# Order of weight reads, Wo centring and first transposes ahead of the loop of a fused retrieval and hashed-expert kernel

**Profiler page.** The page is one execution under the profiler, slowest core; times in us unless marked ns, Lnnn a source line. Parts: engine busy times, 40 slices in busy tenths (PEclk is TensorE's granted clock), DMA queues, the critical chain, the costliest instruction groups (busy, mean ns, idle before and its releaser), DMA issues.

```text
span 1038.2 us, 17777 instructions; the slowest of 8 cores (988.8 to 1038.2 us)
## 1 busy us (share of the span) xinstructions
PE 878.7 (85%) x5871; PEld 536.2 (52%) x5871; DVE 790.2 (76%) x1090; ACT 521.1 (50%) x897; POOL 377.2 (36%) x348
## 2 busy tenths in 40 slices
PE   5956687957899988988899988888997997999974
PEld 1211333535666555655565655455665665666631
DVE  5623305487899987988799988788797997999983
ACT  0000032346667765665656665556565665675640
POOL 2413200021255443544354434343444444433421
PEclk9977698988999999999999999899999999999988
DMA  8896997257599999999999999999999999999851
GB/s 246 249 206 149 182 236 156 32 112 141 97 182 187 184 171 198 199 182 179 197 181 184 181 187 184 184 187 187 192 187 184 192 177 190 199 170 176 157 112 41
DMA packets 36602, 180.10 MB, mean 173 GB/s; under 512 B 7456, under 2 KB 7584, under 8 KB 22048
## 3 DMA queue, kind: packets, MB, share of 16 engines
q0 software_dynamic: 31184, 161.51, 84.2%
q1 hardware_dynamic: 5328, 17.46, 5.7%
HBM read 327.83 MB, written 16.78 MB: 332 GB/s over the span
## 4 chain that ended last, share of the span: by engine, by line
DMA 36%; DVE 23%; issue 19%; PE 13%; ACT 5%; POOL 2%; DVEq 1%; ACTq 0%; SPq 0%; POOLq 0%
DMA xb<-x,idx 20%; DMA ew<-ew,idx 8%; DMA xb<-x 5%; DVE work L950 5%; DVE work L992 5%; DVE work L935 4%; ACT work L677 4%; DMA out<-yb,idx 3%; DVE work L958 3%; PE E_ps L590 2%; DVE retT L972 2%; PE K_ps L428 1%; PE Q_ps L428 1%; PE O_ps L521 1%; PE Q_ps L486 1%
## 5 line engine op out<-in xcount | busy, mean ns | idle before, releaser
L590 PE MATMUL E_ps<-ew,xnT 128*128 128x512 bf16 x1024 | 248.1, 395 | 44.1 <-DMA ew<-ew,idx 43.2
L671 ACT ACTIVATE work<-work 128x1024 f32<-128x1024 f32 x64 | 67.8, 1059 | 255.5 <-DVE work L992 255.5
L590 PEld LDWEIGHTS E_ps<-ew,xnT 128*128 128x128 bf16 x1024 | 101.6, 101 | 165.0 <-issue 68.2
L950 DVE TENSOR_TENSOR_SCAN work<-mask,work 128x1024 f32<-128x1024 bf16 x64 | 146.7, 2292 | 4.6
L342 POOL DMA_INDIRECT ew<-ew,idx x64 | 94.2, 1472 | 151.6 <-PE E_ps L590 101.0
L356 POOL DMA_INDIRECT out<-yb,idx x64 | 72.8, 1137 | 176.1 <-DVE yb L1026 170.3
L521 PE MATMUL O_ps<-wo_sb,retT 128*128 128x512 bf16 x512 | 123.1, 384 | 10.0 <-DVE yb L1014 9.8
L563 PE MATMUL K_ps<-xnT,wck_sb 128*128 128x256 bf16 x1024 | 129.0, 282 | 1.3 <-ACT work L644 1.3
L563 PE MATMUL Q_ps<-xnT,wcq_sb 128*128 128x256 bf16 x1024 | 125.9, 277 | 0.0
L652 ACT ACTIVATE work<-work,psc 128x256 f32<-128x256 f32 x256 | 116.4, 502 | 12.7 <-ACT work L644 1.1
L563 PE MATMUL V_ps<-xnT,wv_sb 128*128 128x256 bf16 x1024 | 122.6, 273 | 0.0
(11 more groups left out here) (163 smaller groups left out, 1093.7 us busy)
## 6 DMA issues: line engine op xcount, KB each, us to landing
xb<-x SPq DMA_DIRECT2D x32, 512.0 KB, 7.1
ew<-wo POOLq DMA_DIRECT2D x6, 512.0 KB, 31.4
ew<-wkp POOLq DMA_DIRECT2D x2, 1024.0 KB, 16.5
wcq_sb<-wk POOLq DMA_DIRECT2D x4, 512.0 KB, 30.7
ew<-wqp POOLq DMA_DIRECT2D x2, 1024.0 KB, 13.9
work<-wq POOLq DMA_DIRECT2D x4, 512.0 KB, 22.2
wv_sb<-wv POOLq DMA_DIRECT2D x1, 2048.0 KB, 49.9
ew<-ew,idx POOLq DMA_INDIRECT x128
```

The costliest lines, as they stand in the source:

```text
L590: i = t.matmul(E_ps[:, :], xnT_of(hc // 4, j, h), ew[q][:, j * 512:(j + 1) * 512], start=(q < 4 and j == 0), stop=(q >= 4 and j == NJ - 1))
L671: s.activation(out=u_b, in_=w1, func=AF.Abs).then_inc(a_abs, 1)
L950: at_a = own.inc(v.tensor_tensor_scan(out=w1, data0=mask[:], data1=w1, initial=0.0, op0=ALU.mult, op1=ALU.add))
```

**Old kernel.**

| what | number |
|---|---|
| median time | 1039.55 us |
| time of the profiled execution | 1040.13 us |
| its span, slowest core (core 6) | 1038.2 us |
| spans of the 8 cores | 988.8 to 1038.2 us |
| PE busy | 878.7 us (85%) |
| DVE busy | 790.2 us (76%) |
| ACT busy | 521.1 us (50%) |
| POOL busy | 377.2 us (36%) |
| software queue q0, packets' time as a share of 16 engines' span | 84.2%, 161.51 MB |
| HBM read | 327.83 MB |

**Reference program.**

```python
xn = layernorm(x)                                  # per row of 1024, no gain, eps 1e-5
# recurrent part
key, value, query = xn @ Wk.T + bk, xn @ Wv.T + bv, xn @ Wq.T + bq
kp = tanh(key   @ Wkp.T + bkp) * phase_scale
qp = tanh(query @ Wqp.T + bqp) * phase_scale
mr = cumsum_in_chunks_of_64(value * cos(kp))
mi = cumsum_in_chunks_of_64(value * sin(kp))
ret = (mr * cos(qp) + mi * sin(qp)) / sqrt(1024)
s = xn + layernorm(ret, ln_g, ln_b) @ Wo.T + bo
# expert part: chunks of 128 rows, 64 experts of 1024 x 1024
emb  = mean over the 128 rows of xn
proj = emb @ hyperplanes                           # 6 bits
e1 = bits of (proj > 0);  e2 = e1 with the bit of the smallest |proj| flipped
g = silu(0.5 * (xn @ expert[e1] + xn @ expert[e2]))
out = x + s * g
```

**Patch.** In GpSimd's program the reads ahead of the loop change their order. Wkp was issued with Wk after chunk 20 of the statistics; now Wkp's halves are issued after chunks 22 and 23, Wk's quarters after chunks 26 to 29. Wqp and Wq were issued right after the statistics, ahead of Wo; now Wo goes first, then Wqp and Wq. Wv was issued ahead of the five gathers of x; now it follows them. Gathers into `xb[5]`, `xb[6]` and the slots 2 and 6 of `ew` (which wait for Wo) are issued ahead of the gathers into slots 0 and 1 (which wait for Q's fold).

In TensorE's program the transposes of the first tile move into K's fold: groups 0 and 1 ahead of its product 6, groups 2 and 3 ahead of its product 10. The product with ones for Wo's column sums moves between the two folds, the product for the output bias from step 1 to the end of the stage ahead of the loop, and the column half of Q's bias behind Q's fold. VectorE centres Wo and adds the output bias before the loop. Both products with ones now use the banks E and O, not S and O.

```diff
-            def phase_matrix(w, nm, first, big, landed):
-                for hh in range(2):
-                    g.dma_start(out=ew[first + hh][:], in_=w_h[nm + "p"][
-                        :, hh * 4096:(hh + 1) * 4096]).then_inc(d_w[nm + "p"], 16)
-                for q in range(4):
-                    g.dma_start(out=big[:, q * 2048:(q + 1) * 2048], in_=w_h[nm][
-                        :, q * 2048:(q + 1) * 2048]).then_inc(landed[q], 16)
+            def half_of_phase(nm, first, hh):
+                g.dma_start(out=ew[first + hh][:], in_=w_h[nm][
+                    :, hh * 4096:(hh + 1) * 4096]).then_inc(d_w[nm], 16)
+
+            def quarter(big, nm, landed, q):
+                g.dma_start(out=big[:, q * 2048:(q + 1) * 2048], in_=w_h[nm][
+                    :, q * 2048:(q + 1) * 2048]).then_inc(landed[q], 16)
 
             for c in range(NC):
                 row_stats(c)
-                if c == 20:
-                    phase_matrix(0, "wk", 4, wk_sb, d_wk)
-            phase_matrix(1, "wq", 0, wq_sb, d_wq)
+                if 22 <= c < 24:
+                    half_of_phase("wkp", 4, c - 22)
+                if 26 <= c < 30:
+                    quarter(wk_sb, "wk", d_wk, c - 26)
             g.wait_ge(p_emb, NC)
             for j in range(NJ):
                 g.dma_start(out=wo_f[j], in_=wo_h[j * 128:(j + 1) * 128, :]).then_inc(d_wo, 16)
-            g.dma_start(out=W["wv"][:], in_=w_h["wv"]).then_inc(d_w["wv"], 16)
+            for hh in range(2):
+                half_of_phase("wqp", 0, hh)
+            for q in range(4):
+                quarter(wq_sb, "wq", d_wq, q)
...
             g.wait_ge(v_idx, 1)
             for p in range(5):
                 gather_x(p)
+            g.dma_start(out=W["wv"][:], in_=w_h["wv"]).then_inc(d_w["wv"], 16)
             g.wait_ge(p_fold, 16)
             gather_other(0)
             gather_other(1)
+            g.wait_ge(v_wo, 16)
+            g.wait_ge(v_accb, 1)
+            gather_x(5)
+            gather_other(2)
+            gather_hub(2)
+            gather_x(6)
             g.wait_ge(p_fold, 32)
             gather_hub(0)
             gather_hub(1)
-            g.wait_ge(v_wo, 16)
-            g.wait_ge(v_accb, 1)
-            gather_x(5)
-            gather_hub(2)
-            gather_other(2)
-            gather_x(6)
             gather_hub(3)
...
                     if m % 4 == 0:
                         t.wait_ge(landed[m // 4], 16)
+                    if w == 0 and m in (6, 10):
+                        transposes((m - 6) // 2)
+                        transposes((m - 6) // 2 + 1)
...
             bias_rows(0, wkp_sb)
+            bias_cols(0)
+            t.wait_ge(v_bcol, 1)
             fold(0, wkp_sb, wk_sb, d_wk)
-            t.wait_ge(v_bcol, 1)
-            for G in range(4):
-                transposes(G)
+
+            t.wait_ge(v_accg, 1)
+            for half, bank in ((0, E_ps), (1, O_ps)):
+                t.matmul(bank[:, :], ones_f, yb[:, half * 512:half * 512 + 512],
+                         start=True, stop=True).then_inc(p_cm, 1)
             t.wait_ge(d_w["wqp"], 32)
             bias_rows(1, wqp_sb)
             fold(1, wqp_sb, wq_sb, d_wq)
-
-            t.wait_ge(v_accg, 1)
-            for half, bank in ((0, S_ps), (1, O_ps)):
-                t.matmul(bank[:, :], ones_f, yb[:, half * 512:half * 512 + 512],
-                         start=True, stop=True).then_inc(p_cm, 1)
+            t.wait_ge(a_T, 4)
+            bias_cols(1)
+
+            t.wait_ge(v_accb, 1)
+            t.wait_ge(v_wo, 16)
+            for half, bank in ((0, E_ps), (1, O_ps)):
+                t.matmul(bank[:, :], ones_f, gb[:, half * 512:half * 512 + 512],
+                         start=True, stop=True).then_inc(p_lnb, 1)
...
-            bias_out(0)
-            for G in range(5):
-                xn_half(G)
-            bias_out(1)
-            wo_acc(yb[:, 0:D], C_G, v_accg)
-            wo_acc(gb[:], C_B, v_accb)
...
+            bias_row_out(0)
+            bias_col_out(0)
+            for G in range(5):
+                xn_half(G)
+            wo_acc(yb[:, 0:D], C_G, v_accg)
+            wo_acc(gb[:], C_B, v_accb)
+            bias_row_out(1)
+            wo_centred()
+            bias_col_out(1)
+            out_bias()
...
-                if n == 0:
-                    wo_centred()
-                if n == 2:
-                    out_bias()
```

More of the change, by code:

```diff
@@ L423, in tensor_program, with bias_rows, bias_cols @@
             t.wait_ge(v_const, 3)
+            def bias_rows(w, wp):
+                for half, bank in ((0, V_ps[1]), (1, S_ps)):
+                    for j in range(NJ):
+                        i = t.matmul(bank[0:2, :],
+                                     bhl[:, w * 16 + j * 2:w * 16 + j * 2 + 2],
+                                     wp(j, half * 512, half * 512 + 512),
+                                     start=(j == 0), stop=(j == NJ - 1))
+                    i.then_inc(p_row, 1)
+            def bias_cols(w):
+                t.wait_ge(v_row, 2 * w + 2)
+                for f in range(NJ):
+                    i = t.matmul(T_ps[:, f:f + 1], row2[w][:, f * 128:(f + 1) * 128],
+                                 ones_f[0:2, 0:1], start=True, stop=True)
+                i.then_inc(p_bcol, 1)
             for c in range(NC):
@@ L458, in tensor_program @@
             i.then_inc(p_perm, 1)
[L460 to L475, removed]
             def fold(w, wp, wn, landed):
@@ L573, in tensor_program @@
                     out_product(n - 5)
[L574 to L581, removed]
                 hc = n - ELAG
                 if 0 <= hc < NHC:
-                    if hc > 0:
+                    if hc == 0:
+                        t.wait_ge(v_bo, 1)
+                    else:
                         t.wait_ge(a_silu, hc)
@@ L618, in scalar_program @@
                     in_=fold_bank[q % 3][:, :], func=AF.Copy).then_inc(a_fold, 1)
-                if q == 15:
-                    for G in range(4):
-                        evict(G)
+                if q in (5, 9):
+                    evict((q - 5) // 2)
+                    evict((q - 5) // 2 + 1)
             for n in range(LAST):
@@ L840, in wo_acc, with bias_row_out @@
                         own.inc(i)
-            def bias_out(w):
+            def bias_row_out(w):
                 for half, bank in ((0, V_ps[1]), (1, S_ps)):
@@ L846, in bias_out, with bias_col_out @@
                                   in_=bank[0:2, :]).then_inc(v_row, 1)
+            def bias_col_out(w):
                 v.wait_ge(p_bcol, w + 1)
```

**After the run.** Run time went down by 1.0%.

The changed kernel takes 1028.29 us, median of four executions (before, beside it: 1038.89 us). The ratio to before is 0.9899 with a 95% interval of 0.9852 to 0.9946: faster by about 1%, 10.6 us by the medians, 6 to 15 us by the interval. The forecast was 1027.5 us.

What follows compares the result with a forecast made beforehand. The DMA queue bounds the stage up to about 157 us, then TensorE's program order; mid-loop the DMA engines are saturated. 1039.5 - 9 (centring) - 3 (sooner gather) gives about 1027.5 us, range 1016 to 1037 us.

Steps and rivals of the forecast that it cites:

- The centring costs its 12 us on the path: Between steps 0 and 1, VectorE's centring of Wo delays step 1 by 12.0 us; some 9 us of that gain remain.
- a later start of the loop: Start of the loop, from gather plus 60 us: near 203 us against 200.
- Wv held the queue ahead of the first gather for 13 us: DMA queue ahead of the loop: with Wv behind the gathers, the first gather lands near 143 us instead of 156.94.
- the two terms: First gather of x: about 13 us from Wv's move, perhaps some us more because x is read nearly alone.
- The stop inside K's fold stretches the way from the gather to the loop from 43 to 60 us: TensorE ahead of the loop: ten products, 17 us, now follow the gather that product 6 waits for.
- a sooner gather: Stage ahead of the loop: a gather landing sooner may give 3 to 5 us more; 3 us entered the sum.
- An earlier start is kept through the saturated loop: Middle of the loop: the first expert product and slot refilling come earlier, so the saturated part begins and ends earlier too.
- The reason given: DMA engines, saturated mid-loop (share 1.02): an earlier start lasts only if it closes idle time, share 0.01 from 180 to 200 us.
- The way to a slower kernel: Ahead of the loop: gather no earlier, products exposed, loop at 217 us, 5 us late after centring credit: 1045 us; slower 0.07.
- the ten products: TensorE's products of 1.73 us each, 17 us, that ran before product 6 of K's fold and now follow it.

**Why the prediction was right.**

The forecast was 1027.5 us in a range of 1016 to 1037 us, 12 us less than before; the changed kernel took 1028.29 us beside 1038.89 us, 10.6 us less.

The main cause of the gain is that the centring of Wo left step 0 of the loop. With the centring put back there, and with it what depends on it (the product and the addition of the output bias, and the gathers that wait for the centring), but all the new reads and transposes kept, the kernel took 1038.57 us with a ratio to before of 0.9992 (0.9961 to 1.0024): by the ratio nothing is left of the gain, by the undisturbed medians 3.2 us. As medians of the eight cores, step 1's first binding instruction (VectorE's first work on the values of step 0) starts at 218.4 us before, 208.1 us after and 218.5 us with the centring put back. Of the 10.3 us between before and after, the loop's earlier start gives 1.6 and the shorter step 0 gives 8.7.

**The centring costs its 12 us on the path.** Right in mechanism, but the size was too large. VectorE spent 12.0 us on it between step 0 and step 1, but step 1 would have had to wait 3.2 us for ScalarE at that place anyway, so its removal gives 8.7 us. The prediction took the full 12.0 us as the gain of the centring and subtracted 3 us for a later start of the loop.

**Wv held the queue ahead of the first gather for 13 us.** Right in mechanism, but the size was too small. With Wv alone put back ahead of the gathers, the first gather landed at 152.1 us instead of 136.0, 16.1 us later. The Trainium skill, page "DMA: Bandwidth & Descriptors", section "Two DMAs through the same engine are not ordered", says that within one queue of one DMA engine descriptors (the pieces of a transfer) start in order; the 16.1 us agree with that. With the rest of the new order the gather came 17.6 us sooner (153.6 to 136.0), 23 us on the slowest core. K's weights, issued behind chunks 22 to 29 and not all at once behind chunk 20, are worth 6.7 us of it once Wv is out of the way. With Wv ahead, all the other new places together gave only 1.5 us (152.1 against 153.6), so the two terms can't be added.

**The stop inside K's fold stretches the way from the gather to the loop from 43 to 60 us.** Right: 44.4 us before, 60.4 us after (from the medians of the cores). So the loop begins at 196.4 us instead of 198.0, although the gather lands 17.6 us sooner. The prediction had the loop 3 us late, then allowed 3 to 5 us for a sooner gather and counted 3: no change. Measured it is 1.6 us early, and the centring gives 3.3 us less than counted. That the sum came out within 2 us (12 us foretold, 10.6 measured) is in part luck: the two errors point in opposite directions.

**What the sooner gather could give at all.** This the prediction missed, without harm to its number. Before the change TensorE waited for more than 2 us only once in this stretch, 5.2 us for the gather with K's fold already done (median of the cores; 5.1 us on the slowest). Its own work from the first product of K's fold to the loop is some 70 us. So the loop could gain those 5.2 us and the 6.2 us by which the indices, and with them K's fold, come sooner, about 11 us and never 17.6. With the transposes behind K's fold and VectorE's sum over Wo ahead of the halves of x that wait for the gather, it did, on the other of the two chips: the loop began at 186.8 us. In the changed kernel TensorE stops for 10.8 us inside the fold instead of 5.2 us behind it (medians), and most of that gain is lost.

**Two orders hold that time, not the stop alone.** With only the transposes put back behind K's fold TensorE no longer stopped inside it, but the loop began at 197.9 us, no sooner: TensorE then waited 10.0 us for VectorE's sum over Wo, which stands in VectorE's program behind the halves of x. With only the sum moved ahead of those halves the loop began at 194.9 us. With both moved it began at 186.8 us, and the kernel took 1011.81 us beside 1019.24 us for the sum moved alone on the same chip. Each of the two orders holds the loop's start where the other does.

**An earlier start is kept through the saturated loop.** Right. On one chip, step 1 at 209.6, 214.6, 218.5 and 224.0 us (transposes back, K's weights at chunk 20, centring back, Wv ahead) went with undisturbed times of 1027.4, 1032.4, 1035.5 and 1043.7 us, the last from two executions: 14.4 us of start, 16.3 us of time.

The reason given, that the start must also close idle time of the DMA engines, agrees with the traces in the main. These are the first 300 us of core 6, the slowest, before, after and with the centring put back (us, busy us and instructions of PE, PEld, DVE, ACT and POOL, granted clock, DMA share, GB/s):

```profile
0.00:300.00 300.00, 224.17 (x1095) 108.47 (x1096) 158.89 (x277) 80.37 (x138) 72.08 (x121) 0.87 0.76 164
0.00:300.00 300.00, 232.46 (x1197) 116.69 (x1198) 171.99 (x292) 90.93 (x156) 74.70 (x125) 0.91 0.81 175
0.00:300.00 300.00, 223.15 (x1104) 108.59 (x1105) 159.76 (x279) 81.63 (x140) 72.96 (x121) 0.90 0.80 166
```

The idle time, 300 us times (1 - share), is some 72, 57 and 60 us here, so on this core alone it does not tell the last two kernels apart; as medians of the eight cores it is 72, 60 and 68 us. The bytes moved by 300 us go with the times on this core too: 49.33 MB before, 52.38 MB after, 49.71 MB with the centring put back. No run separates the earlier start of step 1 from the earlier gathers that come with it, so which of the two carries the gain through the loop stays open.

**The way to a slower kernel** was a gather that lands no sooner, with the ten products exposed. The ten products did move behind the gather; the gather did land sooner. With Wv put back ahead of the gathers, the gather landed at 152.1 us and the loop began at 212.3 us, and the two undisturbed executions took 1040.5 and 1046.8 us, near the 1045 us named.

**What to carry to other kernels.**

Where a queue serves in order, list what stands ahead of the transfer that the next stage needs and move behind it what is needed last; one 2 MB weight was worth 16 us at that transfer. Then ask how long the next engine really waits for that transfer (here 5 us, not the 17.6 us by which it came sooner), and follow the won time through the program order of every engine to the next meeting point: here the place of the transposes in TensorE's program and that of the sum in VectorE's each held the loop back, and moving only one of them changed its start by 1.5 us at most, both by 8 to 10 us. One-off work belongs where its engine would be idle, and what it costs in a pipeline step is its length less the wait that it covers (12.0 less 3.2 us here).

**What the runs showed of the hardware.**

The stop inside K's fold cost TensorE a little more than its length. In the changed kernel the engine had run at a granted clock of 1.00, its upper level of 2.4 GHz, stood still for 9.3 us, and in the window from 130 to 140 us was granted 0.51, about the lower level of 1.2 GHz. The eight matmuls of the next product of the fold took 3.41 us on the chain instead of 1.73, those of the one after it 1.92. The Trainium skill, page "TensorE: Matmul & The Clock Gate", section "Part 1: The HAM clock gate", states these two levels and that an idle TensorE falls to the lower one; the trace agrees.

Two chips of the same kind, one session on each, gave the unchanged kernel 1038.7 and 1024.2 us (undisturbed medians of 20 and 18 executions), a difference of 1.4%, larger than the effect studied. The comparison with before on the same chip is what makes the ratios above usable.
